# A chunked state-space scan: the state kept on 32 rows per pair of heads, in four row groups

**Profile.** One profiled execution on the slowest core, in us unless ns is written; L12 is line 12 of the kernel. 1 busy time (PEld: TensorE's weight loads), 2 busy tenths in 40 slices (PEclk: granted clock), 3 DMA queues, 4 the chain that ended last, 5 costly groups with the idle time before them and its releaser, 6 DMA issues.

```text
span 847.2 us, 17216 instructions; the slowest of 8 cores (843.9 to 847.2 us)
## 1 busy us (share of the span) xinstructions
PE 747.4 (88%) x6768; PEld 616.9 (73%) x6768; DVE 724.7 (86%) x1167; ACT 603.4 (71%) x1215; POOL 217.9 (26%) x213
## 2 busy tenths in 40 slices
PE   0399598999999999999999999999989996899995
PEld 0254476778778777878787787778767785799995
DVE  4689499999999999999999899999985552389996
ACT  0263569787878878796888788787876851588884
POOL 2005621112122211211122221111113100155655
PEclk9999799999999999999999999999989997799998
DMA  8800000000000000000000000000000001011111
GB/s 259 257 1 1 0 1 2 2 20 2 20 2 21 20 2 20 2 19 2 21 1 21 20 2 20 2 19 2 21 1 20 21 2 40 11 57 53 61 57 66
DMA packets 17776, 24.67 MB, mean 29 GB/s; under 512 B 2816, under 2 KB 14240, under 8 KB 17312
## 3 DMA queue, kind: packets, MB, share of 16 engines
q1 hardware_dynamic: 17696, 23.57, 8.7%
HBM read 17.28 MB, written 6.29 MB: 28 GB/s over the span
## 4 chain that ended last, share of the span: by engine, by line
PE 53%; DVE 20%; ACT 16%; issue 6%; DMA 2%; POOL 1%; SPq 1%; DVEq 0%; POOLq 0%; ACTq 0%
PE proj L570 8%; PE proj L559 6%; DVE conv_out L1145 6%; PE turned L804 5%; PE proj L522 5%; DVE bc_acc L1191 3%; PE y_sums L689 3%; PE y_sums L679 3%; PE ring L814 3%; ACT state_diag L844 3%; PE y_sums L814 3%; ACT conv_out L844 2%; ACT L844 2%; PE ring L724 2%; ACT y_affine L844 2%
## 5 line engine op out<-in xcount | busy, mean ns | idle before, releaser
L1145 DVE SCALAR_TENSOR_TENSOR conv_out<-conv_in,w_conv,conv_out 128x512 f32<-128x512 f32 x336 | 258.6, 834 | 10.4 <-ACT conv_out L844 10.4
L427 POOL TENSOR_TENSOR ln_rs<-ln_vm,minus_half 128x1 f32<-128x1 f32 x32 | 17.6, 549 | 456.7 <-DVE ln_vm L1372 456.7
L570 PE MATMUL proj<-gate,w_out 128*128 128x256 f32 x540 | 124.8, 386 | 4.2 <-DVE xb L1200 3.6
L570 PEld LDWEIGHTS proj<-gate,w_out 128*128 128x128 f32 x540 | 102.8, 193 | 20.7 <-issue 6.6
L844 ACT ACT_TABLE_LOAD x66 | 84.7, 1283 | 2.5 <-PEq L1480 1.3
L844 ACT ACTIVATE y_affine<-turned,chan 128x128 f32<-128x128 f32 x192 | 70.0, 461 | 1.4 <-PE turned L578 1.4
L844 ACT ACTIVATE gate<-proj 128x512 f32<-128x512 f32 x48 | 28.3, 589 | 59.6 <-PE proj L559 59.4
L844 ACT ACTIVATE state_diag<-state 32x512 f32<-32x512 f32 x96 | 59.9, 624 | 12.3 <-DVE state L1340 11.6
L844 ACT ACTIVATE x_d<-conv_out,d_chan 128x128 f32<-128x128 f32 x192 | 59.3, 392 | 0.0
L679 PE MATMUL y_sums<-state_diag,cs 96*64 96x384 f32 x256 | 48.4, 499 | 10.2 <-ACT state_diag L844 10.2
L559 PE MATMUL proj<-xz_hi,w_z_hi 128*128 128x256 f32 x288 | 53.1, 293 | 4.4 <-issue 4.4
(11 more groups left out here) (178 smaller groups left out, 1713.8 us busy)
## 6 DMA issues: line engine op xcount, KB each, us to landing
xb<-in_x SPq DMA_DIRECT2D x8, 768.0 KB, 13.0
xres<-in_x SPq DMA_DIRECT2D x16, 384.0 KB, 4.0
out<-gate SPq DMA_DIRECT2D x32, 192.0 KB, 1.9
gate<-in_w_xbc SPq DMA_DIRECT2D x1, 1152.0 KB, 9.9
conv_out<-in_w_z SPq DMA_DIRECT2D x1, 1152.0 KB, 8.6
w_out<-in_w_out SPq DMA_DIRECT2D x1, 1152.0 KB, 11.8
xres<-in_band_c SPq DMA_DIRECT2D x1, 220.5 KB, 2.7
mix<-in_to_group SPq DMA_DIRECT2D x2, 48.0 KB, 8.1
```

What stands on the lines that cost most here:

```text
L427: e.tensor_tensor(ln_rs[:, 0:1], ln_vm[:, 0:1], minus_half[:, 0:1], ALU.pow).then_inc(y_rstd, 1)
L570: mm = e.matmul(proj[1][:, n * HALF:(n + 1) * HALF], w_out[:, k, m * P:(m + 1) * P], gate[:, h, k], start=(k == 0), stop=(k == ZC - 1))
L1145: e.scalar_tensor_tensor(out=acc, in0=conv_in[:, c, dy:ROWS + dy, dx:dx + W], scalar=w_conv[:, c, tap:tap + 1], in1=acc, op0=ALU.mult, op1 ...
```

**Starting point.**

| what | value |
|---|---|
| median of 3 runs | 848.94 us (848.42 to 849.52) |
| profiled execution, slowest core, first to last instruction | 847.2 us |
| the eight cores of it | 843.9 to 847.2 us |
| granted TensorE clock of the slowest core, mean | 0.974 of full speed |
| TensorE busy | 747.4 us (88%) |
| VectorE busy | 724.7 us (86%) |
| ScalarE busy | 603.4 us (71%) |
| GpSimd busy | 217.9 us (26%) |
| chain that ended last | TensorE 53%, VectorE 20%, ScalarE 16%, issue 6% |

**Task.**

```python
A_cumsum = jnp.cumsum(A, axis=-1)
L = jnp.exp(segsum(A))
Y_diag = jnp.einsum('bclhn,bcshn,bhcls,bcshp->bclhp', Cm, Bm, L, X)
decay_states = jnp.exp(A_cumsum[:, :, :, -1:] - A_cumsum)
states = jnp.einsum('bclhn,bhcl,bclhp->bchpn', Bm, decay_states, X)
...
decay_chunk = jnp.exp(segsum(A_last))
new_states = jnp.einsum('bhzc,bchpn->bzhpn', decay_chunk, states)
...
state_decay_out = jnp.exp(A_cumsum)
Y_off = jnp.einsum('bclhn,bchpn,bhcl->bclhp', Cm, states, state_decay_out)
Y = (Y_diag + Y_off).reshape(b, seqlen, h, p)
```

**Patch.** The state now has 128 rows: rows 0 to 63 hold the state at the first chunk, rows 64 to 127 at the second, and in each half 32 rows for an even pair and 32 for an odd pair of heads, with three slots of 128 columns. The product with the state is twelve products of 32 rows by 64 columns of weights and 128 moving columns, each pair of heads with its own 32 rows; they read the state itself, and `state_diag`, its copy and its clearing are gone. The new terms of both chunks go to one bank, `ring[0]`, and C is turned into `ring[1]` by six 64x64 products with the identity, once the exponentials have been read from there. VectorE's mask works on 128x384 elements instead of 96x512; each of the two state updates is three instructions of 64x128 instead of two of 96x128. The even pairs of heads are summed in the first bank of `y_sums`, the odd ones in the second. The setup sums the decays of both chunks in one product.

```diff
-        for mask, bank in ((upto[:], y_sums[:, 0]), (after, y_sums[:, 1]), (ones[:, 0], ring[0][0:SG]), (ones[:, 1], ring[1][0:SG])):
+        for mask, bank in ((upto[:], y_sums[:, 0]), (after, y_sums[:, 1]), (same_chunk, ring[0])):
...
-                def of_state(j):
+                def of_state(g):
 
-                    for c in range(2):
-                        own = slice(c * CK, (c + 1) * CK)
-                        mm = e.matmul(y_sums[own, j, 0:HB], cs[:, j, own], state_diag[:, c, j], start=False, stop=True,
-                                      tile_position=(0, c * CK), skip_group_check=True)
+                    for j in range(2):
+                        for c in range(2):
+                            own = slice(c * CK, (c + 1) * CK)
+                            rows = slice((2 * c + j) * Q, (2 * c + j + 1) * Q)
+                            mm = e.matmul(y_sums[own, j, g * P:(g + 1) * P], cs[rows, g], state[rows, s % 2, g],
+                                          start=False, stop=True, tile_position=((2 * c + j) * Q, c * CK),
+                                          skip_group_check=True)
                     return mm
...
                 e.wait_ge(x_transposed_read, START + s + 1)
-                for j in range(SJ):
-                    mm = e.transpose(turned[0:SG, j, HB:HB + P], bc_scaled[:, 1, j * SG:(j + 1) * SG], ident[:])
+                e.wait_ge(decay_exps_ready, s + 1)
+                for g in range(SLOTS):
+                    for c in range(2):
+                        own = slice(c * CK, (c + 1) * CK)
+                        mm = e.matmul(ring[1][own, g * CK:(g + 1) * CK], bc_scaled[own, 1, g * SROWS:(g + 1) * SROWS],
+                                      ident[own, own], start=True, stop=True, tile_position=(c * CK, c * CK),
+                                      skip_group_check=True)
                 mm.then_inc(c_transposed, 1)
-                e.wait_ge(decay_exps_ready, s + 1)
-                for j in range(SJ):
-                    for g in range(PAIR_GROUPS):
-                        pair = j * PAIR_GROUPS + g
-                        for c in range(2):
-                            own = slice(c * CK, (c + 1) * CK)
-                            mm = e.matmul(ring[c][g * Q:(g + 1) * Q, j * P:(j + 1) * P], bc_scaled[own, 0, pair * Q:(pair + 1) * Q],
-                                          x_dt[own, i % 2, pair * P:(pair + 1) * P], start=True, stop=True,
-                                          tile_position=(c * CK, g * Q), skip_group_check=True)
+                for pair in range(ZC):
+                    for c in range(2):
+                        own = slice(c * CK, (c + 1) * CK)
+                        at = c * CK + pair % 2 * Q
+                        mm = e.matmul(ring[0][at:at + Q, pair // 2 * P:(pair // 2 + 1) * P],
+                                      bc_scaled[own, 0, pair * Q:(pair + 1) * Q],
+                                      x_dt[own, i % 2, pair * P:(pair + 1) * P], start=True, stop=True,
+                                      tile_position=(c * CK, at), skip_group_check=True)
                 mm.then_inc(state_product, 1)
                 if not first:
-                    e.wait_ge(cs_stored, s + 1)
                     y_transpose(s - 1)
...
-                e.wait_ge(state_spread, s + 1)
-                for j in range(SJ):
-                    mm = of_state(j)
+                e.wait_ge(cs_stored, s + 1)
+                e.wait_ge(state_added, START + 2 * s + 1)
+                for g in range(SLOTS):
+                    mm = of_state(g)
                 mm.then_inc(y_summed, 1)
...
                 e.wait_ge(c_transposed, s + 1)
-                act(cs[:], turned[0:SG, :, HB:HB + P], ACT.Copy).then_inc(cs_stored, 1)
-
-            def spread_state(s):
-
-                e.wait_ge(state_added, START + 2 * s + 1)
-                for g in range(PAIR_GROUPS):
-                    own = slice(g * Q, (g + 1) * Q)
-                    a = act(state_diag[own, :, :, g * P:(g + 1) * P], state[own], ACT.Copy)
-                a.then_inc(state_spread, 1)
+                act(cs[:].rearrange("p g l -> p (g l)"), ring[1][:, 0:SLOTS * CK], ACT.Copy).then_inc(cs_stored, 1)
...
-                e.tensor_tensor(gained[:], ring_banks[0:SG, :, 0:SJ * P].rearrange("p c (j d) -> p c j d", j=SJ),
-                                pair_mask[:].unsqueeze(1).unsqueeze(1).to_broadcast([SG, 2, SJ, P]), ALU.mult).then_inc(state_gain, 1)
+                e.tensor_tensor(gained[:], ring[0][:, 0:SLOTS * P].rearrange("p (g d) -> p g d", g=SLOTS),
+                                pair_mask[:].unsqueeze(1).to_broadcast([P, SLOTS, P]), ALU.mult).then_inc(state_gain, 1)
                 e.wait_ge(state_gain, s + 1)
                 e.wait_ge(state_added, START + 2 * s)
-                for j in range(SJ):
-                    ins = e.scalar_tensor_tensor(out=state[:, 1, j], in0=state[:, 0, j], scalar=e_all[:, 0, s, j:j + 1],
-                                                 in1=gained[:, 0, j], op0=ALU.mult, op1=ALU.add)
+                for g in range(SLOTS):
+                    ins = e.scalar_tensor_tensor(out=state[SROWS:P, s % 2, g], in0=state[0:SROWS, s % 2, g],
+                                                 scalar=e_all[0:SROWS, s, g:g + 1], in1=gained[0:SROWS, g],
+                                                 op0=ALU.mult, op1=ALU.add)
                 ins.then_inc(state_added, 1)
...
-                e.wait_ge(state_spread, s + 1)
-                for j in range(SJ):
-                    ins = e.scalar_tensor_tensor(out=state[:, 0, j], in0=state[:, 1, j], scalar=e_all[:, 1, s, j:j + 1],
-                                                 in1=gained[:, 1, j], op0=ALU.mult, op1=ALU.add)
+                e.wait_ge(state_added, START + 2 * s + 1)
+                for g in range(SLOTS):
+                    ins = e.scalar_tensor_tensor(out=state[0:SROWS, (s + 1) % 2, g], in0=state[SROWS:P, s % 2, g],
+                                                 scalar=e_all[SROWS:P, s, g:g + 1], in1=gained[SROWS:P, g],
+                                                 op0=ALU.mult, op1=ALU.add)
                 ins.then_inc(state_added, 1)
```

More of the change, by code:

```diff
@@ L54 @@
 HB = DI // 2
-PAIR_GROUPS = 3
-SG = PAIR_GROUPS * Q
-SJ = HEADS // (2 * PAIR_GROUPS)
+SLOTS = ZC // 2
+SROWS = 2 * Q
 SN = HEADS * NS
@@ L106 @@
 GN_CONSTS = ["to_group", "from_group"]
-CONSTS = ["w_dt", "neg_a", "dt_bias", "ident", "after", "w_xbc", "w_bc", "w_conv", "b_conv", "upto", "upto_rel", "ones"]
+CONSTS = ["w_dt", "neg_a", "dt_bias", "ident", "after", "w_xbc", "w_bc", "w_conv", "b_conv", "upto", "upto_rel", "same_chunk"]
 LATE_CONSTS = ["w_z", "d_chan", "head_mask", "c_sel", "pair_mask", "chan", "w_out"]
@@ L149, in build @@
         c_sel = sb("c_sel", P, P)
-        pair_mask = sb("pair_mask", SG, P)
-        gained = sb("gained", SG, 2, SJ, P)
-        head_mask = sb("head_mask", SG, SG // NS)
+        pair_mask = sb("pair_mask", P, P)
+        gained = sb("gained", P, SLOTS, P)
+        head_mask = sb("head_mask", P, SROWS // NS)
         dt_bias = sb("dt_bias", P, HEADS)
@@ L174, in build @@
         to_from = sb("to_from", P, NSUB, 2, HEADS)
-        e_all = sb("e_all", SG, 2, NSUB, SJ)
+        e_all = sb("e_all", P, NSUB, SLOTS)
         a_hi = sb("a_hi", P, NSUB * HEADS, dtype=F32R)
@@ L200, in build @@
         after = mix_flat[:, 0:P]
-        ones = mix_flat[:, P:P + 2 * SG].rearrange("p (c n) -> p c n", c=2)
-        groups_at = P + 2 * SG + KC * GROUPS
-        to_group = mix_flat[:, P + 2 * SG:groups_at].rearrange("p (k g) -> p k g", k=KC)
+        same_chunk = mix_flat[:, P:2 * P]
+        groups_at = 2 * P + KC * GROUPS
+        to_group = mix_flat[:, 2 * P:groups_at].rearrange("p (k g) -> p k g", k=KC)
         from_group = mix_flat[0:GROUPS, groups_at:groups_at + C]
@@ L208, in build @@
         bc_scaled = sb("bc_scaled", P, 2, SN)
-        cs = sb("cs", SG, SJ, P)
+        cs = sb("cs", P, SLOTS, CK)
         x_dt = sb("x_dt", P, 2, DI)
@@ L215, in build @@
             "p (c n k) -> p c n k", c=len(FIRST_PE), n=TAPS)
-        e_total = [y[0:SG, 0:NSUB * HEADS], bc_scaled[0:SG].rearrange("p k n -> p (k n)")]
-        e_masked = y[0:SG, NSUB * HEADS:2 * NSUB * HEADS]
+        e_total = y[:, 0:NSUB * HEADS]
+        e_masked = y[:, NSUB * HEADS:2 * NSUB * HEADS]
         sp0, sp1, sp2 = a_lo, y[:, 0:NSUB * HEADS], y[:, NSUB * HEADS:2 * NSUB * HEADS]
-        state = sb("state", SG, 2, SJ, P)
-        state_diag = sb("state_diag", SG, 2, SJ, HB)
+        state = sb("state", P, 2, SLOTS, P)
         ln_st = sb("ln_st", P, 2, 6)
@@ L318, in build @@
         state_gain = sem("state_gain")
-        state_spread = sem("state_spread")
         bc_tap = sem("bc_tap")
@@ L368, in _ @@
                 b_conv=b_conv[:], chan=chan[:], d_chan=d_chan[:], head_mask=head_mask[:], c_sel=c_sel[:], pair_mask=pair_mask[:], dt_bias=dt_bias[:], neg_a=neg_a[:], upto=upto[:], upto_rel=upto_rel[:],
```

(48 more changed lines are left out.)

**After the run.** The kernel now needs 1.4% more time.

The changed kernel takes 860.41 us (median of 4 runs, 860.2 to 860.76) against 849.17 us for the kernel before in the same comparison: a ratio of 1.0135, 95% interval 1.0123 to 1.0147. It is slower by 11 us where a gain of 14 us was forecast.

The account below looks back on a forecast made before the run. It counted TensorE first, saving near 39 us, but took VectorE to set the gain: net 5 us worse, at most about 26 us of idle time to give back, half of what is left used, about 14 us; 835 us, between 825 and 846.

Parts of the forecast that it names:

- a gain of 14 us: Whole kernel: about 14 us faster, from using half of what is left of VectorE's idle time; faster given 0.88.
- VectorE's 12.8 us wait for ScalarE's block-diagonal copy: VectorE over the scan: this 12.8 us wait vanishes, leaving VectorE 5 us worse after the added updates and smaller mask.
- Half of VectorE's other idle time: VectorE: at most about 26 us can be given back in all; half of what is left is used, about 14 us.
- some 20 us more: VectorE's other idle time besides the 10.4 us before the taps; may shrink as TensorE and ScalarE run ahead.
- The price of the updates: VectorE, 32 slots: six updates a slot instead of four, each about 0.34 us, 22 us more; mask about 4 us less.
- TensorE alone would save near 39 us: TensorE over 32 slots: 25 us less state product, waits of 10.2 and 7.2 us gone, about 3 us given back.
- The product with the state: TensorE, end of each slot: 1.44 us falls to 0.65 us, 0.8 us less a slot, 25 us over 32 slots.
- Turning C: TensorE: six small products instead of two transposes give back about 3 us of the saving.
- the new terms: TensorE: already twelve products of 128 columns on small tiles at 0.58 us, the model for the new state products.
- the 17.4 us of waits for ScalarE: TensorE: waits for the block-diagonal copy (10.2 us) and for the C copy before y's transposes (7.2 us) both go.
- The way to the other side: VectorE sets every slot's pace, no other idle time is recovered, updates cost net 5 us: 854 us; slower given 0.07.

**Why the prediction was wrong.**

**The main cause.** VectorE sets the pace of the 28 slots that carry the convolution's taps (all but the last tile's), and the change puts 0.75 us more on it in each: two more state updates, 0.53 us, and three late starts, 0.35 us, less 0.13 us for the smaller mask. A late start is one that comes 0.11 to 0.13 us late because the instruction reads or writes from another first row than the one in front. In the third and fourth slot of the fourth of eight tiles VectorE was busy for 18.46 of 18.56 and 18.26 of 18.77 us before the change; these slots became 0.75 and 0.62 us longer, at full clock. Three timing probes that alter the recurrence show it: one instruction in place of three in each state update, with TensorE's and ScalarE's work untouched, brought 860.4 us back to 847.0; both updates on the same rows, with instructions of the same number and shape, brought it to 851.7; both together gave 834.6 us.

**VectorE's 12.8 us wait for ScalarE's block-diagonal copy vanishes and pays for most of the updates: this step failed.** The prediction set that wait, read from one sum over the whole scan, against 18 us for the updates and the mask, and came to a net 5 us. It vanished, but it had all been in the last tile (16.0 us in 4 waits from 637 us on), which has no taps and where VectorE isn't the limit. The first three slots of that tile became 1.9 us shorter. In the 460 us where VectorE is the limit there was nothing of it.

**Half of VectorE's other idle time will be used: this step failed too.** The prediction counted 10.4 us before the taps and some 20 us more, and booked half of the 26 us that were left as the gain of 14 us (half is 13). Of the 20 us more, 11.0 us lay in the last tile again (7.0 us for ScalarE's `mix` and 4.0 us for a projection). In tiles two to seven VectorE waited 13 us for others, 10.4 of them for ScalarE's first taps in six slots, and there something did come back: these waits fell to 4.0 us in the changed kernel, and the first slot of a tile stayed at 17.8 us. The third and fourth slot had nothing to give.

The second slot grew by 0.18 us only, as its taps took 0.47 us less. They run beside two products of GpSimd (`a_tri`). Start, us, what, before:

```profile
349.29 7.82 DVE L1145 SCALAR_TENSOR_TENSOR conv_out<-conv_in,w_conv,conv_out 128x512 f32<-128x512 f32 x8
349.74 1.63 POOL L440 TENSOR_TENSOR a_tri<-a_hi,upto_rel 128x768 fp32r<-128x768 f32 x1 [0.93 <-PE ring L724]
351.32 1.92 POOL L440 TENSOR_TENSOR a_tri<-a_lo,upto_rel 128x768 fp32r<-128x768 f32 x1
```

After:

```profile
356.82 1.48 POOL L435 TENSOR_TENSOR a_tri<-a_hi,upto_rel 128x768 fp32r<-128x768 f32 x1
357.35 7.35 DVE L1140 SCALAR_TENSOR_TENSOR conv_out<-conv_in,w_conv,conv_out 128x512 f32<-128x512 f32 x8
358.26 1.92 POOL L435 TENSOR_TENSOR a_tri<-a_lo,upto_rel 128x768 fp32r<-128x768 f32 x1
```

A tap that starts while such a product runs ends only 0.55 to 0.59 us after the product does: it takes up to 1.97 us and not 0.74. GpSimd no longer waits 0.93 us for TensorE, so its products start 0.53 us ahead of the taps and not 0.45 us behind the first, and hold the taps up for less.

**The price of the updates was near right by luck: one term too large, one put at nothing.** The prediction had six updates at 0.34 us instead of four, less 4 us for the mask: net 18 us over 32 slots. In a row, updates start 0.263 us apart, since each begins before the one in front has ended, so two more are 0.53 us and not 0.69. The mask gave 0.13 us a slot, as said. The three late starts, 0.35 us a slot or 10 us over 28 slots, were put at nothing. Together 0.75 us, or 21 us over 28 slots. The seven tiles became 10.7 us longer; the rest came back in the six first slots (some 4.6 us), the six second ones (3.4 us) and the fourth of the seventh tile (2.4 us). The last is the clock: before the change VectorE waited 2.6 us there for sums of TensorE, which ran at half the clock for 6.8 us, on most cores.

**TensorE alone would save near 39 us: too high, and not on the limit.** The product with the state fell from 1.44 to 0.81 us, where 0.65 was said. Turning C took 0.28 us more, where 0.1 was said: twelve instructions instead of two, 0.50 us to the start of the new terms instead of 0.31, and a first start 0.09 us later behind the instruction in front. And the new terms, taken as unchanged, rose from 0.58 to 0.79 us on four tiles of the array instead of six. TensorE's starts show it, for turning C, the new terms and what follows them, before:

```profile
372.56 0.38 PE L735 MATMUL turned<-ident,bc_scaled 128*96 128x128 f32 x2
372.87 0.65 PE L743 MATMUL ring<-x_dt,bc_scaled 64*32 64x128 f32 x24
373.46 0.76 PE L578 MATMUL turned<-ident,y 128*128 128x128 f32 x5
```

And after, with the product with the state and what follows it below:

```profile
342.25 0.56 PE L739 MATMUL ring<-ident,bc_scaled 64*64 64x64 f32 x12
342.75 0.86 PE L747 MATMUL ring<-x_dt,bc_scaled 64*32 64x128 f32 x24
343.54 0.66 PE L574 MATMUL turned<-ident,y 128*128 128x128 f32 x4
...
350.78 0.89 PE L677 MATMUL y_sums<-state,cs 32*64 32x128 f32 x24
351.60 0.66 PE L705 MATMUL turned<-ident,conv_out 128*128 128x128 f32 x4
```

That is 0.63 less, 0.28 more and 0.21 more: 0.14 us a slot, 4.5 us over 32 slots, and the 17.4 us of waits for ScalarE, 22 us and not 39. The waits did go, and came back as waits for VectorE, here in tiles two to seven of the kernel after:

```profile
PE proj L565 <- DVE xb L1195: 20.2, 6, 5.2
PE proj L554 <- DVE xb L1195: 5.9, 6, 1.5
```

With the state's product halved in the kernel before, the executions undisturbed by a lower clock took 845.9 and 846.0 us: 3 us for 20 us of TensorE work.

**The way to the other side was named, but too small.** That VectorE sets the pace of every slot and nothing of its idle time is recovered was put at 854 us, since the 12.8 us had been taken off there as well. Without them it would have been 867 us, and the measured 860.4 us lies between.

**What stays open.** The very first slot became 1.0 us longer by the medians of the cores and 1.5 us between the two slowest (17.6 to 19.1 us). There VectorE waits 1.1 us for TensorE's new terms on the slowest core, 0.2 us before the change. How much of this is TensorE's longer products, and how much its half clock, which reaches 4.8 us into that slot and 3.9 us before, was not tested; nor why the clock fell in the slots where it did.

**What to carry to other kernels.**

When two engines are both nearly full, put the added work on a table of stages, not on a sum over the kernel: a wait is worth something only in the stage where its engine is the limit, and the chain of waits by itself (53% TensorE here) does not say which of two full engines has slack. A layout that saves another engine a copy but cuts an update into more instructions is paid on the engine that issues them: in a probe with TensorE's and ScalarE's work as changed, but no more VectorE work than before and no late starts, a loss of 11 us became a gain of 14. Keep the short instructions of a full VectorE on the same first row as their neighbours, or put those that can't be next to each other: of three updates in a row, only the first started late.

**What the runs showed of the hardware.**

VectorE's instructions overlap by about 0.08 us when they follow each other on the same first row (taps of 0.74 us start 0.66 us apart), and lose 0.11 to 0.13 us when an operand's or the output's first row is another than the one in front had: three late starts a slot in the changed kernel, two with only the second update on rows 64 to 127, none with all on rows 0 to 63, at the same shapes. The Trainium skill, page "VectorE: DVE Perf Modes", section "Two Vector instructions with no wait between them", says that an instruction whose inputs or output start in another group of 32 partitions than those before it in the same memory is held until all earlier VectorE instructions have finished. The traces agree in each of these cases: the late starts come 0.03 us after the end of the instruction in front. Where an instruction waits for the result of the one in front anyway, the change costs nothing more: the changed kernel's first update, which writes to row 64 on, starts 0.577 us behind the mask, as it does with all updates on rows 0 to 63.

A tap of 0.74 us that started while GpSimd ran a product `a_tri` ended 0.55 to 0.59 us after that product, in all 36 cases of the kernel before (the longest took 1.97 us); the 300 other taps took 0.74 to 0.75 us.

An update of 64 rows and 128 columns takes as long as one of 96 rows (341 against 345 ns); one of 384 columns takes 0.61 us, and starts the next 0.53 us later.

Twelve float32 products of 128 columns took 0.58 us on six 64x32 tiles of TensorE, 0.79 us on four such tiles and 0.81 us on four 32x64 tiles.
